# A decoder layer on eight cores: the order of the low parts at the outset and before the experts, and the unused matmuls at the outset

## What was changed

On ScalarE, key_high(0) goes ahead of the first query's rotation, wv is split between the two halves of query 0, and wq3 changes places with wo0. On VectorE, key_low(0) stands behind the low part of wq1, wv's low part stands between the two halves of query 0, and query(1, 0) ahead of rotate_key(1). On GpSimd, wo0's low part goes from before turn 0 to turn 2, and the gate part of chunk 3 goes from turn 16 to behind the wait for the shares. Three more unused matmuls stand ahead of the first transposes (6 for 3), and one behind the first key. The loads of wq3 and wo0 change places too, since they follow split_order.

```diff
--- before.py
+++ after.py
@@ -49,7 +49,7 @@
 CTX_AFTER = 9
 OWN_AFTER = 14
 
-WARM_START, WARM_NORMED, WARM_KEY = 3, 1, 0
+WARM_START, WARM_NORMED, WARM_KEY = 6, 1, 1
 BRIDGE_KEY, BRIDGE_QUERY, BRIDGE_TURN, BRIDGE_PROBS, BRIDGE_ROWS, BRIDGE_SCORES = 1, 2, 4, 2, 2, 0
 WARM_ROWS, WARM_SCALED, WARM_ROUND, WARM_ROUTER = 12, 6, 1, 1
 OWN = 0
@@ -112,7 +112,7 @@
     PIECES = PROJ + OUTS
     piece_no = {name: n for n, name in enumerate(PIECES)}
 
-    split_order = ["wk", "wq0", "wq1", "wv", "wq2", "wo0", "wq3", "wo1", "wo2", "wo3"]
+    split_order = ["wk", "wq0", "wq1", "wv", "wq2", "wq3", "wo0", "wo1", "wo2", "wo3"]
     split_no = {name: n for n, name in enumerate(split_order)}
 
 
@@ -1005,11 +1005,11 @@
                 split_piece("wq0")
                 key(0)
                 split_piece("wq1")
+                key_high(0)
                 query(0, 0)
+                split_piece("wv")
                 query(0, 1)
                 key(1)
-                split_piece("wv")
-                key_high(0)
                 query_high(0, 0)
                 query(1, 0)
                 query_high(0, 1)
@@ -1017,7 +1017,7 @@
                 key_high(1)
                 split_piece("wq2")
                 exps(0, 0)
-                split_piece("wo0")
+                split_piece("wq3")
                 value(0, 0)
                 value(0, 1)
                 query_high(1, 0)
@@ -1073,7 +1073,7 @@
                     if turn == 5:
                         split_piece("wo3")
                     if turn == 0:
-                        split_piece("wq3")
+                        split_piece("wo0")
                     pt_half(turn - 1, 1)
                     query(turn + 2, 1)
                     if turn >= 1:
@@ -1411,15 +1411,15 @@
                 key(0)
                 rotate_key(0)
                 lower_piece("wq1")
+                key_low(0)
                 query(0, 0)
+                lower_piece("wv")
                 query(0, 1)
                 key(1)
                 rotate_query(0, 0)
-                lower_piece("wv")
                 rotate_query(0, 1)
-                key_low(0)
+                query(1, 0)
                 rotate_key(1)
-                query(1, 0)
                 maxima(0, 0)
                 rotate_query(1, 0)
                 query(1, 1)
@@ -1713,7 +1713,6 @@
                 query_times_sin(1, 0)
                 query_low(0, 1)
                 query_times_sin(1, 1)
-                lower_piece("wo0")
                 query_low(1, 0)
                 query_low(1, 1)
                 key_times_sin(2)
@@ -1725,7 +1724,7 @@
                         lower_piece("wq3")
                     if turn >= 1:
                         query_low(turn + 1, 1)
-                    if 3 <= turn <= 5:
+                    if 2 <= turn <= 5:
                         lower_piece(f"wo{turn - 2}")
                     if turn == CTX_AFTER + 1:
                         ctx_rounding()
@@ -1754,7 +1753,6 @@
                         low_parts(1, UP, DOWN)
                         second_rstd(8)
                         low_parts(2, GATE, UP, DOWN)
-                        low_parts(3, GATE)
 
                 pool.wait_ge(amax_ready, 1)
                 pool.wait_ge(ctx_scale, 1)
@@ -1766,7 +1764,7 @@
                 pool.wait_ge(third_rstd, 1)
                 nc.gpsimd.tensor_tensor(third_scale[:], rstd_own[:, 1:2], dq_scale[:], ALU.mult).then_inc(third_scaled, 1)
                 pool.wait_ge(shares_ready, 1)
-                low_parts(3, UP, DOWN)
+                low_parts(3, GATE, UP, DOWN)
                 for c in range(TURN_CHUNKS + 1, CHUNKS):
                     low_parts(c, GATE, UP, DOWN)
```

## The program it belongs to

```python
def reference(x, ctx_2048, mask_Bx1xS2_ff0, q_kernel, k_kernel, v_kernel, out_kernel, router_w, gate_w, up_w, down_w):
    # x: (4, 256, 256); 16 query heads, 4 key heads, D = 128, window W = 128
    def attn(x):
        q, k, v = x @ q_kernel, x @ k_kernel, x @ v_kernel        # split in heads
        q, k = rope(q), rope(k)                                   # u * cos + rotate_half(u) * sin
        scores = einsum(q, k of this and the last block) / sqrt(D), masked to the window
        return softmax(scores) @ v, heads joined, @ out_kernel
    def xattn(x, ctx):                                            # both to FP8 and back, by their largest value
        return einsum('bmk,bkn->bmn', fp8(x), fp8(ctx)) + mask
    def ffn(x):
        probs = softmax(x @ router_w.T); rw, sel = top_k(probs, 4); rw /= sum(rw)
        return sum over e of w_tok(e) * (silu(x @ gate_w[e].T) * (x @ up_w[e].T)) @ down_w[e].T
    x = x + attn(layernorm(x))
    x = x + xattn(layernorm(x), ctx_2048)
    x = x + ffn(layernorm(x))
```

## Baseline

| what | value |
| --- | --- |
| time, median of three runs | 279.85 us |
| the profiled execution, its time | 279.38 us |
| its span (slowest core, core 6) | 277.3 us |
| spans of cores 0 to 7 | 273.9, 276.2, 277.0, 276.7, 275.7, 276.9, 277.3, 276.2 us |
| mean granted clock of cores 0 to 7 | 0.988, 0.988, 0.982, 0.981, 0.981, 0.988, 0.982, 0.988 |
| busy on core 6: PE, DVE, ACT, POOL | 259.4, 236.6, 218.9, 195.0 us |

### Profiler output for the unedited kernel

How to read it: one execution, slowest core, us unless ns; L and a number is a source line. 1 busy time by engine, 2 the same in 40 slices (tenths; PEclk the granted TensorE clock), 3 DMA queues, 4 the chain that set the end, 5 groups by cost and what they waited for, 6 DMA issues and landing times.

```text
span 277.3 us, 5719 instructions; the slowest of 8 cores (273.9 to 277.3 us)
## 1 busy us (share of the span) xinstructions
PE 259.4 (94%) x1841; PEld 238.5 (86%) x1841; DVE 236.6 (85%) x654; ACT 218.9 (79%) x567; POOL 195.0 (70%) x167
## 2 busy tenths in 40 slices
PE   6597789899999999999999999999999999889996
PEld 2386578798999999999999998999999999589995
DVE  2649979999998889889999898979998777767984
ACT  1568689999989999697889897989888989346621
POOL 0128669956599969849687578668576869719980
PEclk9669999999999999999999999999999999999999
DMA  6999300000000000000000002700039200491000
GB/s 146 286 283 316 130 1 0 2 0 4 1 4 0 0 2 1 2 1 0 2 1 2 0 4 89 254 1 2 0 118 315 82 2 0 137 331 45 1 2 20
DMA packets 4637, 17.96 MB, mean 65 GB/s; under 512 B 768, under 2 KB 1664, under 8 KB 3456
## 3 DMA queue, kind: packets, MB, share of 16 engines
q1 hardware_dynamic: 4608, 17.60, 20.1%
HBM read 17.47 MB, written 0.13 MB: 63 GB/s over the span
## 4 chain that ended last, share of the span: by engine, by line
PE 60%; ACT 13%; DVE 10%; POOL 6%; issue 6%; DMA 3%; SPq 0%; ACTq 0%; DVEq 0%; POOLq 0%
PE proj_ps L513 17%; PE acc_ps L513 10%; PE o_ps L513 7%; PE pt_ps L579 5%; PE score_ps L513 5%; ACT probs L942 4%; PE score_ps L566 3%; DMA proj_raw<-wq_in 3%; PE up_ps L513 3%; POOL low_middle L447 3%; PE gate_ps L513 3%; ACT swap L880 2%; DVE q_rot L1181 2%; PE acc L814 2%; ACT swap L881 1%
## 5 line engine op out<-in xcount | busy, mean ns | idle before, releaser
L942 ACT ACTIVATE probs<-probs,row_max 128x128 f32<-128x128 f32 (+1 forms) x128 | 57.2, 450 | 5.9 <-DVE row_max L1200 5.2
L1645 POOL TENSOR_TENSOR probs<-probs,row_inv 128x512 f32<-128x512 f32 (+1 forms) x32 | 49.4, 1544 | 7.7 <-DVE row_inv L1223 7.7
L513 PE MATMUL proj_ps<-xnt_hi,proj_hi 128*128 128x256 f32 x160 | 48.3, 302 | 4.3 <-DVE proj_lo L1138 1.3
L1618 POOL TENSOR_TENSOR swap<-swap,sin_sb 128x512 f32<-128x512 f32 x32 | 44.9, 1404 | 9.5 <-ACT swap L881 9.5
L513 PE MATMUL proj_ps<-xnt_lo,proj_hi 128*128 128x256 f32 x160 | 46.5, 290 | 0.0
L513 PE MATMUL proj_ps<-xnt_hi,proj_lo 128*128 128x256 f32 x160 | 46.5, 290 | 0.0
L1181 DVE TENSOR_TENSOR q_rot<-q_rot,swap 128x512 f32<-128x512 f32 x32 | 37.9, 1184 | 0.5 <-POOL swap L1618 0.4
L513 PEld LDWEIGHTS proj_ps<-xnt_hi,proj_hi 128*128 128x128 f32 x160 | 31.9, 199 | 7.0 <-DVE v_lo L1138 1.7
L513 PE MATMUL acc_ps<-out_hi,o_hi 128*128 128x256 f32 x120 | 33.9, 282 | 0.0
L513 PE MATMUL acc_ps<-out_lo,o_hi 128*128 128x256 f32 x120 | 33.6, 280 | 0.0
L513 PE MATMUL acc_ps<-out_hi,o_lo 128*128 128x256 f32 x120 | 33.5, 279 | 0.0
(11 more groups left out here) (284 smaller groups left out, 821.9 us busy)
## 6 DMA issues: line engine op xcount, KB each, us to landing
raw_middle<-expert_in SPq DMA_DIRECT2D x3, 1152.0 KB, 11.5
raw_end<-expert_in SPq DMA_DIRECT2D x3, 1152.0 KB, 11.5
raw_early<-expert_in SPq DMA_DIRECT2D x2, 1152.0 KB, 9.0
proj_raw<-wq_in SPq DMA_DIRECT2D x4, 512.0 KB, 9.9
out_raw<-wo_in SPq DMA_DIRECT2D x4, 512.0 KB, 18.0
x_res<-x_in SPq DMA_DIRECT2D x4, 256.0 KB, 12.3
ctx_raw<-ctx_in SPq DMA_DIRECT2D x1, 1024.0 KB, 15.2
proj_raw<-wk_in SPq DMA_DIRECT2D x1, 512.0 KB, 6.0
```

The lines of the kernel that those rows point to most:

```text
L513: last = nc.tensor.matmul(dst, a, b_, start=start and n == 0, stop=stop and n == 2, skip_group_check=skip)
L942: last = nc.scalar.activation(p, p, ACT.Exp, bias=row_max[:, s % 2, h, blk:blk + 1], scale=-1.0, accum_out=row_sum[:, s % 2, h, blk:blk + 1])
L1618: nc.gpsimd.tensor_tensor(v, v, sin_sb[:].unsqueeze(1).to_broadcast([P, 2, T]), ALU.mult).then_inc(rope_sin, 1)
L1645: nc.gpsimd.tensor_tensor(p, p, inv, ALU.mult).then_inc(prob_norm, 1)
```

## Expected

The prediction took VectorE and ScalarE to bound the opening, TensorE the turns and a serial chain the tail. It summed 279.85 - 3.0 (opening) + 0.2 (tail) to about 277.0 us, between 275.0 and 279.2.

## Measured

The edit saved 0.6% of the run time.

The changed kernel takes 278.01 us (median of 20 runs) against 279.55 us for the kernel before (20 runs): a ratio of 0.994, 95% interval 0.9919 to 0.996. It is faster by 0.6%, 1.5 us.

What follows compares the result with a forecast made beforehand.

Steps and rivals of the forecast that it cites:

- VectorE's full stretch: Opening, 22 to 35 us: VectorE busy for all 13.00 us while TensorE waits; about 2 us expected to go.
- the opening's gain: Opening: earlier splits and low parts, wo0's low part leaving GpSimd and an earlier clock, overlapping, save about 3 us.
- the tail: After the turns: serial chain ends about 1.3 us earlier, GpSimd's ten parts about 0.5 us later; net loss 0.2 us.
- what the opening gains arrives whole: From opening to end of turns: TensorE is the limit there, so all of about 3 us saved reaches the turns' end.
- some more: Opening: unsized saving from wo0's low part leaving GpSimd, on top of about 2 us on VectorE.
- the likeliest single case: Whole kernel: faster by over 1%, chance 0.50.
- The counter-case: Opening and tail: matmuls delay transposes, clock not held, splits delay query 0, GpSimd loses 1 us more: 281 us; no own chance.

## Afterwards

### Why the prediction was right, and where it was wrong

**The main cause.** The kernel became 1.5 us faster because the opening lost two obstacles, each worth 0.7 to 0.9 us in the end. One was the old order of ScalarE and VectorE, in which the work on the first key and on wv stood in front of the second query's rotation. The other was wo0's low part on GpSimd, beside which an addition of VectorE took 2.6 us for 0.68. The tail took 0.3 us back, and the additional unused matmuls brought nothing that the time shows. The runs that isolate them: with the order of key and wv alone the ratio to the kernel before is 0.9966; with the whole change but wo0 put back where it was it is 0.9994, against 0.994 for the whole; with everything but the unused matmuls 0.9949; with the unused matmuls alone 1.0027. In stretches: the order of key and wv saves 0.6 us from the first transposes to the first maxima (on cores whose clock stayed full: 15.22 us with the old order, on core 0 of the kernel that only had the additional unused matmuls, and 14.60 us in the changed kernel) and 0.2 us after them. These two are the shortest of their kernels; other cores at full clock took 15.8 to 17.2 us with the old order and up to 15.0 in the changed kernel, so the 0.6 us rests on two cores. With this order alone the mean span of all eight cores fell by 0.9 us. wo0's move saves 1.98 us at the end of the opening (8.82 to 6.84) and costs 1.11 us later (200.58 to 201.69), 0.87 us net. Sum: -0.8 - 0.87 + 0.3 = -1.4 us, where the medians differ by 1.54 us; that the two agree so well is in part luck, as the 0.6 us hangs on the choice of cores.

**Right: the place.** The prediction read from VectorE's full stretch from 22 to 35 us that the opening waits for VectorE and ScalarE, and that wv's split and low part can fill gaps before it. They did, at 15.59 and 16.68 us, and the order alone was faster (ratio 0.9966, 0.9938 to 0.9994).

**Wrong: the size of the opening's gain, 3.0 us.** About 1.7 to 1.8 us of it arrived (the 1.54 us by which the medians differ and the tail's 0.3, or the sum of stretches above). Three steps of it failed.

First, the unused matmuls. The prediction compared core 0 (full clock at 14 to 18 us, 273.9 us) with core 6 (half, 277.3 us) and took the difference for something that the matmuls would bring to the core that sets the time. The gap was read rightly: it lies between the first transposes and the first maxima, 15.8 us on core 0 and 19.1 on core 6. But with the matmuls alone the mean clock rose from 0.991 to 0.995 and the kernel took 280.35 us. The time is that of the slowest of 8 cores. In six of the eight profiled executions that is the core that reaches the first maxima last, by a late start of the transposes, by a lower clock, or by both (core 6 of the kernel before started them at 7.92 us, nearly first). On the slowest core of the run with the matmuls alone they ended at 6.88 us, the transposes started at 10.22 us, and the granted clock read 0.63 from 10 to 14 us and 0.51 from 14 to 18. By the Trainium skill ("TensorE: Matmul & The Clock Gate", Part 1) the gate follows how busy the array has been of late; that core's idle 3.34 us ahead of a granted clock of 0.51 agrees. Over 19 executions of the changed kernel, a core whose mean clock was 0.997 or more ended at 273.3 us in the mean and one between 0.985 and 0.99 at 276.3 us, and in no execution were all eight at 0.997 or more. That can't be read as a price of the clock: over 31 executions of the kernel before, the cores at 0.997 or more ended at 276.1 us and those between 0.985 and 0.99 at 275.8, and the column can read 1.00 where matmuls run slower (last section).

Second, "what the opening gains arrives whole", with the remark that wo0's low part has room in turn 2. It has room by GpSimd's busy share, and no room beside VectorE. On core 5 of the changed kernel, GpSimd in turn 2 (out_lo, wo0's low part), VectorE (q_rot, the addition that ends a query's rotation) and TensorE:

```profile
58.65 2.40 POOL L1605 TENSOR_TENSOR out_lo<-out_raw,out_hi 128x1024 fp32r<-128x1024 f32 x1
```

```profile
59.53 2.07 DVE L1181 TENSOR_TENSOR q_rot<-q_rot,swap 128x512 f32<-128x512 f32 x1
```

```profile
62.26 0.39 PE L513 MATMUL proj_ps<-xnt_hi,proj_hi 128*128 128x256 f32 x1 [0.49 <-DVE v_lo L1138]
```

The same addition on core 6 of the kernel before:

```profile
65.03 1.58 DVE L1181 TENSOR_TENSOR q_rot<-q_rot,swap 128x512 f32<-128x512 f32 x1
```

The addition took 2.07 us with out_lo beside it and 1.58 us before, where GpSimd multiplied probabilities beside it. TensorE waited 0.49 us for the v_lo behind it (the low part of the values), a wait that the kernel before does not have. The kernel with only wo0 moved has it too (0.50 us on core 0). Its TensorE, counted from the first maxima and laid beside core 6 of the kernel before, shows where the 1.94 us that VectorE gained went. TensorE was 1.56 us ahead when it went on after the wait for k_rot (at 9.05 us instead of 10.61), so 0.4 us never reached it. It was 1.39 us ahead after a wait for GpSimd's probabilities (0.56 us instead of 0.39), and 0.91 us ahead after the wait for v_lo in turn 2. At the turns' end core 0 was 1.03 us ahead and core 1 0.44 us. On the cores of the second kind TensorE waits 0.29 us for the probabilities at 102.2 us (core 5 of the changed kernel) where its core 0, whose turns are 0.6 us shorter, waits 0.14; the rest of that difference was not followed.

Third, wo0's low part was booked as "some more" beside about 2 us from the order. It was the largest single stall in VectorE's full stretch. VectorE and GpSimd on core 6 of the kernel before, then VectorE at the same place on core 5 of the changed kernel:

```profile
31.07 2.61 DVE L1181 TENSOR_TENSOR q_rot<-q_rot,swap 128x512 f32<-128x512 f32 x1
```

```profile
30.74 2.40 POOL L1605 TENSOR_TENSOR out_lo<-out_raw,out_hi 128x1024 fp32r<-128x1024 f32 x1 [2.43 <-DVE proj_lo L1138]
```

```profile
27.17 0.68 DVE L1181 TENSOR_TENSOR q_rot<-q_rot,swap 128x512 f32<-128x512 f32 x1
```

So 1.9 of the 13.00 us that counted as VectorE's busy time were a wait inside an instruction. With the whole change but wo0 put back, the addition took 2.60 us while GpSimd made out_lo (2.39 us), and 0.68 us where GpSimd was idle. By the Trainium skill ("SBUF — State Buffer", "SBUF: two separate sides") VectorE and GpSimd share a pair of ports that one instruction holds to its end, when VectorE has two SBUF inputs and GpSimd reads SBUF. The trace agrees: with wo0 put back the addition began 0.34 us after out_lo and ended 0.55 us after it, so it waited nearly all of out_lo out, while the v_lo that followed, of which one input is in PSUM, kept its 1.27 us for two in both kernels beside GpSimd's q_lo.

**Right: the tail.** The prediction had the serial chain 1.3 us earlier and a net loss of 0.2 us. Counted from the turns' end, TensorE spreads the row maximum after 4.27 us before and 2.85 us after, 1.42 us earlier; GpSimd starts behind the shares 1.41 us earlier, but with ten parts instead of nine it ends its list after 33.12 us instead of 32.76. TensorE's timeline of the changed kernel shows the new limit, two waits for the last low parts that the kernel before does not have:

```profile
258.42 0.44 PE L513 MATMUL gate_ps<-high_late,x3t_hi 128*128 128x384 f32 x1 [0.45 <-POOL low_end L447]
262.74 0.44 PE L513 MATMUL gate_ps<-high_late,x3t_hi 128*128 128x384 f32 x1 [0.48 <-POOL low_end L447]
```

The end comes 0.3 us later, and with this part put back the stretch is 40.67 us again, that of before.

**The total.** 277.0 us was forecast and 278.0 measured, inside the range of 275.0 to 279.2. The way was right, while the likeliest single case, faster by over 1%, was not: 0.6% lies within 1%. The counter-case (unused matmuls that delay the transposes, 281 us) happened only in part: alone they cost 0.3% (ratio 1.0027, 1.0003 to 1.0051), within the whole change they cost nothing that can be measured (278.01 us against 278.36 without them).

What stays open: wo0's move alone was not told apart from no change by its time (ratio 0.9983, 0.9946 to 1.002), while putting it back cost 0.5%. Its gain rests on the stretches of the traces: from the first maxima to the turns' end the four kernels with wo0 at its old place take 209.4 to 209.6 us in the mean, and the four with it moved 208.5 to 208.9. What the unused matmuls are worth beside the new order stays open too: the mean span of all eight cores is 0.7 us shorter with them (273.86 us for 274.55), the time of the slowest not measurably so.

### What to carry to other kernels

Before a piece of work is moved to an engine's free time, look at what the neighbour runs there: a GpSimd operation on SBUF that has begun just before a VectorE operation with two SBUF operands costs VectorE nearly the whole GpSimd operation (0.68 us became 2.60 us), and a place is free only if both are. VectorE's busy time does not show this: the wait counts as busy, so compare the length of an instruction with its shortest elsewhere. On a program whose time is that of the slowest core, don't take the gap between two cores of one execution for a gain: ask what the cores that come last in other executions would do. A part moved off a serial chain onto a list that is nearly late moves the limit there (1.4 us earlier, then 0.3 us later).

### What the runs showed of the hardware

The moment at which a core's first rows are ready for TensorE differs from core to core and from run to run: the first transposes start between 7.86 and 10.47 us over the 64 cores of the eight profiled executions. On core 7 with the unused matmuls alone the wait behind it was for the load of x (VectorE idle 6.26 us, to 7.54 us). And the granted clock read 1.00 from 0 to 7 us on core 6 of the kernel before and of the changed one, though six records of unused matmuls took 4.18 us (core 6 before) and twelve of the same shape 5.57 us (core 7 with the unused matmuls alone), so the early ones ran slower than the late ones. The same holds later: on core 2 of the kernel with only the order of key and wv changed the clock read 1.00 from 0 to 22 us, yet a matmul of 128x256 took 0.42 us at 12.80 us and 0.28 us at 13.57 us. The length of a matmul is the better witness of the clock at the outset.
